# Three f32r-split chunks and one plain chunk per quad in a graph aggregation, in place of two and two

**Profile.** How to read it: one execution, slowest core, us unless ns; L and a number is a source line. 1 busy time by engine, 2 the same in 40 slices (tenths; PEclk the granted TensorE clock), 3 DMA queues, 4 the chain that set the end, 5 groups by cost and what they waited for, 6 DMA issues and landing times.

```text
span 1092.2 us, 18434 instructions
## 1 busy us (share of the span) xinstructions
PE 920.1 (84%) x3644; PEld 633.4 (58%) x3646; DVE 837.2 (77%) x1756; ACT 543.0 (50%) x953; POOL 608.2 (56%) x526
## 2 busy tenths in 40 slices
PE   2099999259999999999999974699999999999950
PEld 0056665126666666666666652477777777777730
DVE  7988889247877777777767669688888888888847
ACT  0077888222433333333333211387787787778830
POOL 1377777577776756666664000365556665555630
PEclk8589999689999999999999975799999999999985
DMA  9265111177776756666664002599998999999939
GB/s 343 81 121 148 54 40 31 48 202 212 212 205 178 205 159 177 180 177 180 177 178 125 19 0 96 196 332 326 327 335 320 338 323 339 327 329 329 329 136 385
DMA packets 83404, 224.45 MB, mean 205 GB/s; under 512 B 18127, under 2 KB 27215, under 8 KB 82866
## 3 DMA queue, kind: packets, MB, share of 16 engines
q1 hardware_dynamic: 44466, 131.61, 34.4%
q0 software_dynamic: 34304, 84.18, 26.0%
q10 hardware_dynamic: 4608, 8.39, 2.4%
HBM read 202.38 MB, written 38.50 MB: 221 GB/s over the span
## 4 chain that ended last, share of the span: by engine, by line
PE 46%; DVE 15%; POOL 14%; DMA 10%; issue 8%; ACT 5%; DVEq 0%; SPq 0%; ACTq 0%; POOLq 0%
PE psum L602 12%; POOL sort_dram L411 11%; PE psum L271 7%; PE psum L273 7%; PE psum L272 7%; ACT sw_hi L793 4%; DVE sw_lo L1194 4%; DMA scratch<-xn_dram,rec 4%; PE psum L598 4%; PE psum L599 3%; DMA scan<-in_L_ffn_w_dram 3%; PE psum L635 2%; POOL rows L432 1%; DMA rows<-in_L_ffn_w_dram 1%; POOL ys_dram L442 1%
## 5 line engine op out<-in xcount | busy, mean ns | idle before, releaser
L432 POOL DMA_INDIRECT rows<-hw_dram,scan x256 | 261.6, 1022 | 124.8 <-issue 76.1
L759 ACT ACTIVATE gw_hi<-rows,scan x158 | 110.8, 720 | 260.0 <-PE psum L599 229.5
L271 PE MATMUL psum<-sw_hi,xt_hi 128*128 128x512 f32 x448 | 187.3, 418 | 2.1 <-DVE acc L1051 2.1
L273 PE MATMUL psum<-sw_lo,xt_hi 128*128 128x512 f32 x448 | 179.7, 401 | 0.0
L272 PE MATMUL psum<-sw_hi,xt_lo 128*128 128x512 f32 x448 | 179.4, 400 | 0.0
L438 POOL DMA_INDIRECT scratch<-xn_dram,rec x62 | 107.9, 1740 | 123.5 <-DVEq L1186 96.1
L411 POOL DMA_INDIRECT sort_dram<-rec,rows x112 | 125.6, 1122 | 69.1 <-DVEq L925 35.3
L602 PE MATMUL psum<-rows,row_w 128*128 x316 | 163.1, 598 | 0.0
L442 POOL DMA_INDIRECT ys_dram<-scratch,rec x58 | 87.1, 1502 | 117.2 <-ACT scratch L822 102.5
L1027 DVE SCALAR_TENSOR_TENSOR gw_lo<-rows,scan,gw_hi x158 | 118.5, 750 | 35.2 <-issue 18.7
L598 PE MATMUL psum<-gw_hi,row_oh 128*128 x158 | 103.7, 656 | 13.6 <-DVE gw_lo L1027 13.6
(11 more groups left out here) (253 smaller groups left out, 1809.8 us busy)
## 6 DMA issues: line engine op xcount, KB each, us to landing
scan<-in_L_ffn_w_dram SPq DMA_DIRECT2D x96, 512.0 KB, 5.4
rows<-in_L_ffn_w_dram SPq DMA_DIRECT2D x96, 512.0 KB, 5.5
ys_dram<-zeros SPq DMA_DIRECT2D x4, 2048.0 KB, 12.3
rows<-ys_dram SPq DMA_DIRECT2D x12, 512.0 KB, 8.6
acc<-in_x_dram SPq DMA_DIRECT2D x1, 4096.0 KB, 14.6
hw_dram<-scratch ACTq DMA_DIRECT2D x16, 256.0 KB
rows<-hw_dram,scan POOLq DMA_INDIRECT x256, 3.7
xn_dram<-scratch ACTq DMA_DIRECT2D x16, 256.0 KB
```

Source lines behind the costliest of these rows:

```text
L271: pe.matmul(o, a_hi, b_hi, start=first, stop=False)
L273: return pe.matmul(o, a_hi, b_lo, start=False, stop=last)
L432: pool.indirect_dma_start(ring[:, PAIR * j + r], None, hw_dram, bass.IndirectOffsetOnAxis(sdst[:, t:t + 1], 0)).then_inc(gathered[j], 16)
L759: nc.scalar.activation(g_hi[:, bass.ds(((q + b) % 2) * 2 + s, 1), :], ring[:, bass.ds((q % QUADS_RING) * QUAD + 2 * s, 1), :], ACT.Copy, s ...
```

**Timings so far.**

| what | before |
|---|---|
| time, median of 3 | 1099.63 us |
| the profiled execution: time, span | 1094.0 us, 1092.2 us |
| PE busy, weight loads beside it (PEld) | 920.1 us, 633.4 us |
| DVE (VectorE) busy | 837.2 us |
| ACT (ScalarE) busy | 543.0 us |
| POOL (GpSimd) busy | 608.2 us |
| 280 to 600 us of the span: PE busy, DVE busy | 320.0 us, 235.3 us |
| granted TensorE clock in that stretch | 1.00 |
| L1025 row_oh, split chunks | x158, 298 ns each |
| L1027 gw_lo, split chunks | x158, 750 ns each |
| L1031 row_w, plain chunks | x158, 342 ns each (median) |
| L759 gw_hi on ACT | x158, 720 ns each |
| L602 plain products on PE | x316 records for 158 chunks |

**Task.**

```python
HW = layernorm(x) @ W                                   # 2048 x 512, float32
msgs = edge_weight[:, None] * HW[dst]                   # 32768 x 512
x = x + relu(segment_sum(msgs, src, num_segments=2048) + bias)
x = x + ffn(layernorm(x))                               # router, 64 experts (top 2), shared expert
```

**Modification.** Three chunks of each quad are split and the fourth is plain. The four slots of g_hi and g_lo are no longer two pairs used by alternate quads, but are taken in turn by a running number of split chunks; row_oh has three buffers in place of two, row_w one in place of two, and the counts in the waits follow.

```diff
+SPLITS = 3
+SPLIT_SLOTS = 4
...
-        row_oh = sb("row_oh", [P, 2, P], f32r)
-        row_w = sb("row_w", [P, 2, P], fp32)
+        row_oh = sb("row_oh", [P, SPLITS, P], f32r)
+        row_w = sb("row_w", [P, P], fp32)
...
# TensorE
                 with pe.Fori(first, last + 1) as q:
-                    for s in range(2):
-                        slot = bass.ds(((q + b) % 2) * 2 + s, 1)
-                        pe.wait_ge(split_ready, 4 * q + 4 * b + (2 * s + 1))
+                    for s in range(SPLITS):
+                        slot = bass.ds((SPLITS * q + SPLITS * b + s) % SPLIT_SLOTS, 1)
+                        pe.wait_ge(split_ready, QUAD * q + QUAD * b + (s + 1))
                         pe.matmul(psum[:, 0], row_oh[:, s], g_hi[:, slot, :], start=False, stop=True, skip_group_check=True)
                         pe.matmul(psum[:, 0], row_oh[:, s], g_lo[:, slot, :], start=False, stop=True, skip_group_check=True
                                   ).then_inc(split_used, 1)
-                        pe.wait_ge(split_ready, 4 * q + 4 * b + (2 * s + 2))
-                        pe.matmul(psum[:, 0], row_w[:, s], ring[:, bass.ds((q % QUADS_RING) * QUAD + (2 * s + 1), 1), :],
-                                  start=False, stop=True, skip_group_check=True).then_inc(plain_used, 1)
+                    pe.wait_ge(split_ready, QUAD * q + QUAD * b + QUAD)
+                    pe.matmul(psum[:, 0], row_w[:], ring[:, bass.ds((q % QUADS_RING) * QUAD + SPLITS, 1), :],
+                              start=False, stop=True, skip_group_check=True).then_inc(plain_used, 1)
...
# ScalarE
-                    for s in range(2):
-                        act.wait_ge(landed, 2 * q + (s + 1))
-                        act.wait_ge(split_used, 2 * q + 2 * b + (s + 1))
+                    for s in range(SPLITS):
+                        if s % PAIR == 0:
+                            act.wait_ge(landed, 2 * q + (s // PAIR + 1))
+                        act.wait_ge(split_used, SPLITS * q + SPLITS * b + (s + 1))
...
# VectorE
                 with v.Fori(first, last + 1) as q:
-                    for s in range(2):
-                        slot = bass.ds(((q + b) % 2) * 2 + s, 1)
-                        split, plain = bass.ds(QUAD * q + 2 * s, 1), bass.ds(QUAD * q + (2 * s + 1), 1)
-                        v.wait_ge(split_used, 2 * q + 2 * b + (s + 3))
-                        v.tensor_scalar(row_oh[:, s], nodes, ssrc[:, split], None, ALU.is_equal)
-                        v.wait_ge(ghi_ready, 2 * q + 2 * b + (s + 1))
-                        v.scalar_tensor_tensor(g_lo[:, slot, :], ring[:, bass.ds((q % QUADS_RING) * QUAD + 2 * s, 1), :],
-                                               sew[:, split], g_hi[:, slot, :].bitcast(fp32),
+                    for s in range(SPLITS):
+                        slot = bass.ds((SPLITS * q + SPLITS * b + s) % SPLIT_SLOTS, 1)
+                        chunk = bass.ds(QUAD * q + s, 1)
+                        v.wait_ge(split_used, SPLITS * q + SPLITS * b + (s + 2))
+                        v.tensor_scalar(row_oh[:, s], nodes, ssrc[:, chunk], None, ALU.is_equal)
+                        v.wait_ge(ghi_ready, SPLITS * q + SPLITS * b + (s + 1))
+                        v.scalar_tensor_tensor(g_lo[:, slot, :], ring[:, bass.ds((q % QUADS_RING) * QUAD + s, 1), :],
+                                               sew[:, chunk], g_hi[:, slot, :].bitcast(fp32),
                                                ALU.mult, ALU.subtract).then_inc(split_ready, 1)
-                        v.wait_ge(plain_used, 2 * q + 2 * b + (s + 1))
-                        v.tensor_scalar(row_w[:, s], nodes, ssrc[:, plain], sew[:, plain],
-                                        ALU.is_equal, ALU.mult).then_inc(split_ready, 1)
+                    chunk = bass.ds(QUAD * q + SPLITS, 1)
+                    v.wait_ge(plain_used, q + b + 1)
+                    v.tensor_scalar(row_w[:], nodes, ssrc[:, chunk], sew[:, chunk],
+                                    ALU.is_equal, ALU.mult).then_inc(split_ready, 1)
```

More of the change, by code:

```diff
@@ L332, in quad_released @@
             def quad_released(q):
-                used = sp.value_load(quad_free[0:1, q:q + 1], min_val=4, max_val=2 * (QUADS + TILES + 1))
+                used = sp.value_load(quad_free[0:1, q:q + 1], min_val=2, max_val=QUADS + TILES + 1)
                 sp.wait_ge(plain_used, used)
@@ L477, in _ @@
             pe.sem_inc(sort_used, SLOTS)
-            pe.sem_inc(split_used, 4)
-            pe.sem_inc(plain_used, 2)
+            pe.sem_inc(split_used, SPLIT_SLOTS)
+            pe.sem_inc(plain_used, 1)
             pe.sem_inc(tsort_used, 2 * TOPK)
@@ L755, in aggregate @@
                 with act.Fori(first, last + 1) as q:
-                    for s in range(2):
-                        act.wait_ge(landed, 2 * q + (s + 1))
-                        act.wait_ge(split_used, 2 * q + 2 * b + (s + 1))
-                        nc.scalar.activation(g_hi[:, bass.ds(((q + b) % 2) * 2 + s, 1), :],
-                                             ring[:, bass.ds((q % QUADS_RING) * QUAD + 2 * s, 1), :], ACT.Copy,
-                                             scale=sew[:, bass.ds(QUAD * q + 2 * s, 1)]).then_inc(ghi_ready, 1)
+                    for s in range(SPLITS):
+                        if s % PAIR == 0:
+                            act.wait_ge(landed, 2 * q + (s // PAIR + 1))
+                        act.wait_ge(split_used, SPLITS * q + SPLITS * b + (s + 1))
+                        nc.scalar.activation(g_hi[:, bass.ds((SPLITS * q + SPLITS * b + s) % SPLIT_SLOTS, 1), :],
+                                             ring[:, bass.ds((q % QUADS_RING) * QUAD + s, 1), :], ACT.Copy,
+                                             scale=sew[:, bass.ds(QUAD * q + s, 1)]).then_inc(ghi_ready, 1)
             def boundary(b):
@@ L912, in _ @@
             st(v.tensor_reduce(ends[:, 1, 0:1], ends[:, 1, 1:], AX.X, ALU.add))
-            st(v.tensor_scalar(free_f[:], ends[:, 1, 0:1], tok_f[:, 0:1], 2.0, ALU.add, ALU.add))
-            v.tensor_scalar(free_f[:], free_f[:], 2.0, None, ALU.mult).then_inc(free_c, 1)
+            v.tensor_scalar(free_f[:], ends[:, 1, 0:1], tok_f[:, 0:1], 2.0, ALU.add, ALU.add).then_inc(free_c, 1)
             work3 = work[:].rearrange("p (b k) -> p b k", b=TILES)
```

**Outcome.** The edit cost 1.5% of the run time.

The changed kernel takes 1116.74 us (median of 4 runs, 1114.42 to 1121.58), against 1101.11 us of the kernel before on the same chip (4 runs): a ratio of 1.0149, 95% interval 1.0119 to 1.018. It is 15.6 us slower; the forecast was 1129 us, 28 us above the 1101.11 us.

The account below looks back on a forecast made before the run. VectorE was to bound the aggregation loop at 3.30 us per quad: +40 us for 63 iterations, -7 us for first quads, -4 us for first tiles, about +29 us in sum, so 1129 us, range 1111 to 1150 us.

Parts of the forecast that it names:

- VectorE's pace: Aggregation loop: 63 iterations go from 2.66 to 3.30 us because VectorE sets the pace, +40 us.
- the first quads: Aggregation loop: about 16 iterations, the first of each tile, gain 0.41 us each, -7 us.
- the first tiles: Aggregation of the first tiles: they wait for GpSimd's gathers in either case, taking off an estimated 4 us.
- The strongest opposing case: Aggregation loop: VectorE's lead hides the extra low half, TensorE stays limit, gain 32 us, 1068 us; faster given 0.08.
- VectorE's new quad of 3.30 us: Aggregation loop: less one row_w (0.26 us), plus one row_oh and low half (0.19 + 0.67 us).
- the whole recurrence of 2.70 us: Aggregation loop before the change: VectorE's low halves recur every 2.70 us per quad, waiting for nothing but issue.
- TensorE's forecast 2.25 us per quad: Aggregation loop: three split chunks at 0.46 us plus one plain at 0.87 us, 0.41 us less per quad.

**Why the prediction came out right in direction, and too large in size.**

The forecast was a slower kernel, 1129 us with a range of 1111 to 1150 us; the measured 1116.74 us lies in it. VectorE as the new limit was the right mechanism, but the number lies in the range partly by luck: the sum was +40 us for VectorE's pace, -7 us for the first quads and -4 us for the first tiles, and each of the three terms was wrong, the first too large and the other two of the wrong sign.

**Main cause.** VectorE sets the pace of the aggregation loop once a third low half is made per quad. From the second quad of a tile on the trace shows it without idle time, at 2.84 to 2.89 us per quad, against TensorE's 2.64 to 2.72 us before; a tile of five quads takes 14.73 us in place of 13.99. TensorE, without a gap before from 296 to 612 us of the span, was busy for 308.4 of these 316 us after. Two runs bear it out from both sides. With the third low half left out, and all of TensorE's products and slots of the change kept, the kernel took 1099.28 us, no slower than the 1100.92 us of the kernel before. With an unused low half and selection matrix added to the kernel before, and its products kept, it took 1121.94 us.

**Wrong: a gain in the first quad of each tile.** The forecast let the first quad of each tile gain the 0.41 us of TensorE's cheaper products, since VectorE prepares it during the boundary. In tile 8 it took 2.65 us in place of 2.51. VectorE could begin the second quad only when TensorE's first pair of products had freed its matrix, after 1.84 us of waiting, and TensorE then waited for the low half of that second quad. In tiles 3 to 15 the first quads together lost 1.5 us, where 13 x 0.41 = 5.3 us of gain had been counted. The strongest opposing case, in which VectorE's lead hides the extra low half (1068 us), did not happen: the lead did not save even the first quad.

**Wrong: VectorE's new quad of 3.30 us.** The forecast took the whole recurrence of 2.70 us as VectorE's own work and added 0.60. But 0.46 us of it stood at the turn of the loop, as "issue", and was no fixed cost: in both kernels in which VectorE is the slower side this time disappears (2.84 us per quad in the changed kernel, 3.09 us in the one with the unused low half, each the sum of its operation distances). A likely reading, not tested by itself, is that VectorE reached its wait on TensorE for a free matrix a little before it was fulfilled, so that register instructions behind the wait came to lie open; where the wait is already fulfilled they hide behind running operations. The changed kernel shows it where VectorE plainly waited: behind the 1.84 us of waiting at a tile's second quad the low half starts 0.54 us after its matrix, with 0.25 us of issue, and elsewhere in the loop 0.19 us. In tiles 3 to 15 the 51 quads after the first therefore lost 7.9 us, some 0.16 us each, and not 0.64 us each, 33 us.

**Wrong: the first tiles.** The forecast took 4 us off, because the first tiles wait for gathers in either case. The first three tiles lost 6 us instead. In the dense run of VectorE in tile 2 a gather took up to 1.74 us, in the same tile of the kernel before mostly 0.96 us and 1.41 at most, and its rows came late. With the first 24 chunks brought by another queue in both kernels, the loss in tile 2 fell from 4.05 to 0.95 us, and the whole difference from 15.6 to 9.9 us (1109.37 and 1099.46 us). So some 3 of the 15.5 us are shown to go through GpSimd in these executions. The 2 us of tile 0 went away as well, but there the granted clock had been 0.61 in place of 0.79, and with the other queue it was 0.67 in both; how much of the 2 us belongs to the gathers stays open. Some 10 us, the greater part, are VectorE's pace and the hand-over at a tile's start. How much the gathers cost depends on when they are needed: with the unused low half the mean gather was longer still, 1130 ns, and tile 2 did not wait.

**TensorE's forecast 2.25 us per quad was not reached by any run.** In the kernel with the third low half left out the quad took 2.61 to 2.72 us, although VectorE's list, at some 2.17 us by its operation distances, had become shorter than 2.25 us. Argued from the starts, and not tested, this is because VectorE may write row_oh again only when the first pair of the quad before is done. The price of a pair was right where operands are ready (0.47 us from start to start), but TensorE's cheaper quad was worth little here even with that low half gone: 1099.28 us, against 1100.92 us before.

**What to carry to other kernels.**

When two engines recur at nearly the same pace (here 2.66 and 2.70 us), work moved from one to the other need not gain anything: here it lost 15.6 us. Sum the operation distances of both lists first, and follow who hands a buffer to whom at the start of a tile before a lead is counted as gain. Do not count "issue" at the turn of a loop as work: add up the distances within the turn, and see whether the engine just then waits for the other. In this kernel a busier VectorE also went with longer gathers on GpSimd, so look at whether a consumer waits for their landing before calling them off the path.

**What was not expected of the hardware.**

GpSimd's gathers grew with VectorE's load. Their mean was 1022 ns in the kernel before (VectorE busy 837.2 us), 1031 ns with the third low half left out (833.7 us), 1091 ns in the changed kernel (876.0 us) and 1130 ns with the unused low half (895.9 us); with the first 24 chunks taken from GpSimd it was 1031 ns in the kernel before (838.2 us) and 1105 ns in the changed one (875.7 us). GpSimd's timeline in tile 2 of the kernel before, then of the kernel after:

```profile
279.18 0.99 POOL L432 DMA_INDIRECT rows<-hw_dram,scan  x1 [0.31 <-issue]
...
281.74 0.96 POOL L432 DMA_INDIRECT rows<-hw_dram,scan  x1 [0.30 <-issue]
```

```profile
276.74 1.74 POOL L434 DMA_INDIRECT rows<-hw_dram,scan  x1 [0.30 <-issue]
278.79 1.67 POOL L434 DMA_INDIRECT rows<-hw_dram,scan  x1 [0.31 <-issue]
280.76 1.34 POOL L434 DMA_INDIRECT rows<-hw_dram,scan  x1 [0.30 <-issue]
282.41 1.74 POOL L434 DMA_INDIRECT rows<-hw_dram,scan  x1 [0.31 <-issue]
284.45 0.95 POOL L434 DMA_INDIRECT rows<-hw_dram,scan  x1 [0.30 <-issue]
```

In the changed kernel VectorE has no gap from 273.1 us until 284.6 us, where it waits for ScalarE and ScalarE for landed rows, and the gather that starts at 284.45 us takes 0.95 us again. The Trainium skill, page "SBUF — State Buffer", section "Who interferes with whom", says that a VectorE instruction with two SBUF inputs contends with a GpSimd instruction that reads SBUF, and that some one-input VectorE operations (tensor_scalar among them) can, in a two-port mode, hold the port pair that the two engines share. The traces agree in that the six gathers begun in VectorE's gapless run took 1.07 to 1.74 us and the next, at its end, 0.95 us. But an overlap with a low half alone is not enough: in the kernel before the gather at 279.18 us ran beside one (279.45 us, 0.74 us long) and took 0.99 us. Which of VectorE's operations lengthens a gather was not tried, and the cause stays open.
